# Selective scan: units of 4 states by 32 channels, with replicas of delta and u taken from SBUF

## The diff under test

A unit becomes 32 channels by 4 states. A phase goes over two of the four blocks of channels with the four sets of states, then over the other two. Delta and u of a block are replicated by four transfers from SBUF to SBUF, each to every fourth row. B and C are projected as 32 rows; B is split in a high and a low part and replicated for a set by a matmul into PSUM, once for two units, and C's rows go to HBM and come back by broadcasting transfers, as does B for GpSimd's units. The steps are placed anew.

```diff
+    SL = 4
+    CH = P // SL
+    SETS = S // SL
+    BLOCKS = D // CH
+    PAIR = 2 * SETS
...
+    def place(s):
+        k = s % GROUPS
+        return s // GROUPS, k % PAIR // 2, 2 * (k // PAIR) + k % 2
...
+            def store_bc(b, d):
+                after(sp, bc_ready, HALVES * (2 * b + d + 1))
+                sp.dma_start(bc_rows[d], bc[2 * S * d:2 * S * (d + 1), :]).then_inc(bc_stored, 16)
+            def spread_block(rep, source, g, loaded):
+                for r in range(SL):
+                    sp.dma_start(rep[r:P:SL, g, :], source[g * CH:(g + 1) * CH, :]).then_inc(loaded[g], 16)
+            def spread_set(rep, slot, d, row, loaded):
+                sp.dma_start(rep[:, slot, :], bc_rows[d, row:row + SL, :].unsqueeze(0).to_broadcast([CH, SL, L]))\
+                    .then_inc(loaded[slot], 16)
+            def load_first_blocks(b, d):
+                after(sp, delta_ready, 2 * b + d + 1)
+                for g in range(2):
+                    spread_block(d_rep, delta, g, d_rep_loaded)
+            def load_first_u(b, d):
                 after(sp, u_ready, 2 * b + d + 1)
-                sp.dma_start(u_rows[d], pos[P - P // QUADS:P, :]).then_inc(u_stored, 16)
+                for g in range(2):
+                    spread_block(u_rep, u, g, u_rep_loaded)
...
+            def load_sets(phase, d, t):
+                after(sp, ch_ready, GROUPS * (phase - 1) + GROUPS - PAIR + 2 * t + 2)
+                spread_set(C_rep, t, d, S + t * SL, C_rep_loaded)
+                if t % 2 == 0:
+                    spread_set(B_sb, t // 2, d, (t + 1) * SL, B_sb_loaded)
...
             def decay_half(b, s, k):
-                g = group(s % GROUPS)
-                after(act, d_rep_loaded[s % ND], 16 * (UNITS // ND * b + s // ND + 1))
+                d, t, g = place(s)
+                if t == 0:
+                    after(act, d_rep_loaded[g], 16 * SL * (2 * b + d + 1))
...
-                elif step == "B":
-                    act.copy(B_rep[arg][:, cols(half)], src[:]).then_inc(B_ready, 1)
-                elif step == "C":
-                    act.copy(C_rep[arg][:, cols(half)], src[:]).then_inc(C_ready, 1)
+                elif step == "BC":
+                    rows = slice(4 * S * arg + 2 * S, 4 * S * (arg + 1))
+                    act.copy(bc_parts[rows, cols(half)], src[rows, :]).then_inc(bc_ready, 1)
...
+            def high_bc(b, arg, half, bank):
+                after(act, bc_full, HALVES * (2 * b + arg) + half + 1)
+                after(act, B_rep_ready, UNITS // 2 * b + GROUPS // 2 * (arg - 1))
+                rows = slice(4 * S * arg, 4 * S * arg + 2 * S)
+                act.copy(bc_parts[rows, cols(half)], work[bank][rows, :])
+                after(act, bc_stored, 16 * (2 * b + arg - 1))
+                rows = slice(2 * S * arg, 2 * S * (arg + 1))
+                act.copy(bc[rows, cols(half)], work[bank][rows, :])\
+                    .then_inc(bc_high_ready, 1)
...
-            def high_u(phase):
-                after(act, u_ready, phase + 1)
-                after(act, u_stacked, 64 * phase)
-                act.copy(u_hi[:], pos[:]).then_inc(u_hi_ready, 1)
...
             def delta_times_x(b, d):
-                dve.tensor_tensor(pos[:], delta[:], xnT[:], ALU.mult).then_inc(u_ready, 1)
-            def low_u(phase):
-                after(dve, u_hi_ready, phase + 1)
-                dve.tensor_tensor(u_lo[:], pos[:], u_hi[:].bitcast(F32), ALU.subtract).then_inc(u_lo_ready, 1)
+                for g in range(BLOCKS):
+                    after(dve, u_rep_loaded[g], 16 * SL * (2 * b + d))
+                dve.tensor_tensor(u[:], delta[:], xnT[:], ALU.mult).then_inc(u_ready, 1)
             def input_term(b, s):
-                after(dve, u_rep_ready, by_vector(b, s) + 1)
+                d, t, g = place(s)
+                if t == 0:
+                    after(dve, u_rep_loaded[g], 16 * SL * (2 * b + d + 1))
+                if s % 2 == 0:
+                    after(dve, B_rep_ready, UNITS // 2 * b + s // 2 + 1)
-                dve.tensor_tensor(h[:, s % NH, :], u_rep[:], B_rep[s // GROUPS][:], ALU.mult).then_inc(bx_ready, 1)
+                dve.tensor_tensor(h[:, s % NH, :], u_rep[:, g, :], B_rep[:], ALU.mult).then_inc(bx_ready, 1)
...
+            def replicate_B(b, s):
+                d, t, g = place(s)
+                rows = slice(4 * S * d, 4 * S * (d + 1))
                 if s % GROUPS == 0:
-                    after(pe, u_stacked, 64 * (2 * b + d + 1))
+                    after(pe, bc_ready, HALVES * (2 * b + d + 1))
                 after(pe, bx_ready, by_vector(b, s))
                 for half in range(HALVES):
+                    last = pe.matmul(B_rep[:, cols(half)], select[rows, t, :], bc_parts[rows, cols(half)],
                                      start=True, stop=True)
...
-                    if not on_gpsimd(s) and ((now and s < UNITS) or (following and s >= UNITS)):
-                        replicate_u(*((i, s) if s < UNITS else (i + 1, s - UNITS)))
+                    if s % 2 == 0 and ((now and s < UNITS) or (following and s >= UNITS)):
+                        replicate_B(*((i, s) if s < UNITS else (i + 1, s - UNITS)))
```

More of the change, by code:

```diff
@@ L52, in build_scan_and_gate, with last_use @@
     assert D == P and F == BANK and HALVES == 2 and GROUPS == 16
-    assert NB > 2 and UNITS % NCG == 0 and UNITS % NH == 0 and QUADS == SHARE
-    def group(k):
-        return PER_Q * (k % QUADS) + k // QUADS
+    assert NB > 2 and UNITS % NCG == 0 and UNITS % NH == 0 and QUADS == SHARE == BLOCKS == SETS
+    def place(s):
+        k = s % GROUPS
+        return s // GROUPS, k % PAIR // 2, 2 * (k // PAIR) + k % 2
+    def last_use(g):
+        return PAIR * (g // 2) + PAIR - 2 + g % 2
     def on_gpsimd(s):
@@ L77, in build_scan_and_gate @@
     body = [
-        (0, (9, 9, 9, 10), "net1", 2, 0), (0, (10, 10, 10, 10), "net1", 3, 0), (0, (11, 11, 12, 12), "net2", 0, 0),
+        (0, (9, 9, 9, 9), "net1", 2, 0), (0, (10, 10, 10, 10), "net1", 3, 0), (0, (11, 11, 12, 12), "net2", 0, 0),
         (0, (13, 14), "net0", 1, 1), (0, (14, 15), "net0", 0, 1), (0, (15, 16), "net0", 2, 1), (0, (16, 17), "net0", 3, 1),
-        (1, (17,), "turn", 0, 0), (1, (18,), "turn", 0, 1), (1, (18,), "delta", 0, 0), (1, (19,), "delta", 0, 1),
-        (0, (20, 20, 20, 20), "net1", 0, 1), (0, (21, 21, 21, 21), "net1", 1, 1), (0, (21, 21, 22, 22), "net1", 2, 1),
@@ L82, in build_scan_and_gate @@
[L82 to L85, removed]
+        (1, (17,), "turn", 0, 0), (1, (17,), "turn", 0, 1), (1, (18,), "delta", 0, 0), (1, (19,), "delta", 0, 1),
+        (0, (20, 20, 20, 20), "net1", 0, 1), (0, (21, 21, 21, 21), "net1", 1, 1), (1, (21, 22), "BC", 0, 0),
@@ L93, in build_scan_and_gate @@
[L93 to L99, removed]
+        statistics=9, u_1=10, aggregate=10, rough_rstd=11, inverse=11, normalise=(13, 16),
@@ L100, in build_scan_and_gate @@
+        exp_0=20, small_0=21, constants=21, store_bc_0=24, log1p_0=23, softplus_0=24, u_0=27, silu=28,
+        gate_y=U + 3, exp_1=U + 4, small_1=U + 5, skip_term=U + 6, softplus_1=U + 8, store_bc_1=U + 8)
+    start = [(1, {"net0": tuple(min(u, UNITS - 2) for u in units), "BC": (25, 25) if units[0] < U else units}
+              .get(step, units), step, arg, half) for ahead, units, step, arg, half in body if ahead == 1]
+    start.sort(key=lambda part: part[1][0])
     end = [step for step in body if step[0] == 0]
@@ L153, in build_scan_and_gate @@
         delta = sb("delta", [D, L])
-        delta_rows = nc.dram_tensor("delta_rows", [2, D, L], F32).ap()
-        d_rep = sb("d_rep", [P, ND, L])
         pos = sb("pos", [D, L])
[L157 to L164, removed]
+        u = sb("u", [D, L])
+        bc = sb("bc", [P, L])
+        bc_rows = nc.dram_tensor("bc_rows", [2, 2 * S, L], F32).ap()
+        bc_parts = sb("bc_parts", [P, L], F32R)
+        d_rep = sb("d_rep", [P, BLOCKS, L])
+        u_rep = sb("u_rep", [P, BLOCKS, L])
+        B_sb = sb("B_sb", [P, SETS // 2, L])
+        C_rep = sb("C_rep", [P, SETS, L])
         h = sb("h", [P, NH, L])
@@ L172, in build_scan_and_gate @@
         dt_sb = first[:, 4 * D:4 * D + 2 * R].rearrange("p (d r) -> p d r", d=2)
-        a_nat = first[0:GROUPS, 5 * D:7 * D].rearrange("g (d p) -> g d p", d=2)
         second = h[:, NH - 2, :]
-        a_sc = second[0:GROUPS, 0:2 * P].rearrange("g (d p) -> g d p", d=2)
+        a_nat = second[0:BLOCKS, 0:2 * CH * S].rearrange("g (d n) -> g d n", d=2)
+        third = h[:, NH - 3, :]
+        a_sc = third[0:BLOCKS, 0:2 * CH * S].rearrange("g (d t p) -> g d t p", d=2, t=SETS)
         k_in = ch[:, NCG - 1, :].bitcast(U8)
@@ L219, in build_scan_and_gate @@
         u_ready = sem("u_ready")
[L220 to L228, removed]
+        bc_stored = sem("bc_stored")
+        d_rep_loaded = [sem(f"d_rep_loaded{n}") for n in range(BLOCKS)]
+        u_rep_loaded = [sem(f"u_rep_loaded{n}") for n in range(BLOCKS)]
+        B_sb_loaded = [sem(f"B_sb_loaded{n}") for n in range(SETS // 2)]
```

(199 more changed lines are left out.)

95 lines of the change are left out of this document (33 added, 62 removed).

## The program it belongs to

```python
xn = layernorm(x)
# one direction; the other runs over the reversed sequence with its own weights
dbc = einsum('bld,nd->bln', xn, x_proj_w)
delta, Bm, Cm = split(dbc, [32, 48])
delta = softplus(einsum('blr,dr->bld', delta, dt_proj_w) + dt_proj_b)
deltaA = exp(delta[..., None] * A)                    # A = -exp(A_log), 128 x 16
BX = delta[..., None] * Bm[:, :, None, :] * xn[..., None]
hs[l] = deltaA[l] * hs[l-1] + BX[l]                   # the scan over l
y = einsum('blds,bls->bld', hs, Cm) + Dp * xn
# both directions summed
g = silu(ffn(xn))                                     # 256 -> 512 -> 512 -> 128
out = x + (y_forward + y_backward) * g
```

## Where the time went without the edit

| | before |
|---|---|
| time, median of 3 | 1060.7 us (1060.67 to 1066.37) |
| the profiled execution's own time | 1058.5 us |
| its span in the profile | 1056.7 us |
| VectorE (DVE) busy | 88% |
| GpSimd (POOL) busy | 80% |
| TensorE (PE) busy | 73% |
| ScalarE (ACT) busy | 64% |
| DMA moved | 208.40 MB, 197 GB/s on average |

### Profiler output for the unedited kernel

One profiled execution on the slowest core, in us unless ns is written; L12 is line 12 of the kernel. 1 busy time (PEld: TensorE's weight loads), 2 busy tenths in 40 slices (PEclk: granted clock), 3 DMA queues, 4 the chain that ended last, 5 costly groups with the idle time before them and its releaser, 6 DMA issues.

```text
span 1056.7 us, 11945 instructions
## 1 busy us (share of the span) xinstructions
PE 768.9 (73%) x2698; PEld 356.5 (34%) x2698; DVE 935.0 (88%) x942; ACT 679.0 (64%) x1077; POOL 850.4 (80%) x400
## 2 busy tenths in 40 slices
PE   3667777858686886768777786786877858687765
PEld 1233433424233342333324242342433424233331
DVE  4499899898999899898988989979899898999984
ACT  3566866576764776658766577646767476764652
POOL 2198897888987898868988789786897788988985
PEclk9888887978979698888889888888888978979886
DMA  2798969798797988879889886978969897798971
GB/s 62 173 223 212 223 176 230 196 220 203 183 236 189 221 194 198 203 200 236 204 187 215 209 211 167 236 186 205 211 175 229 197 214 183 182 233 211 232 186 40
DMA packets 82225, 208.40 MB, mean 197 GB/s; under 512 B 9088, under 2 KB 34592, under 8 KB 82208
## 3 DMA queue, kind: packets, MB, share of 16 engines
q1 hardware_dynamic: 82208, 208.22, 82.2%
HBM read 176.74 MB, written 14.68 MB: 181 GB/s over the span
## 4 chain that ended last, share of the span: by engine, by line
issue 43%; POOL 27%; PE 9%; DMA 7%; ACT 5%; DVE 4%; SPq 4%; POOLq 1%; DVEq 0%; ACTq 0%
POOL ch L476 17%; DMA u_sb<-u_rows 6%; POOL h L466 5%; PE work L904 3%; POOL small L451 3%; DVE h L787 2%; SPq L323 2%; PE work L925 2%; ACT decay L526 2%; POOL delta L458 2%; DMA d_rep<-delta_rows 1%; ACT L571 1%; SPq L357 1%; PE work L908 1%; POOLq L24 1%
## 5 line engine op out<-in xcount | busy, mean ns | idle before, releaser
L476 POOL TENSOR_TENSOR ch<-h,C_rep 128x1024 f32<-128x1024 f32 x256 | 613.8, 2405 | 152.4 <-DVE h L787 150.9
L787 DVE TENSOR_TENSOR_SCAN h<-decay,h 128x512 f32<-128x512 f32 x512 | 612.5, 1236 | 36.0 <-ACT decay L526 32.1
L526 ACT ACTIVATE decay<-d_rep,neg_A 128x512 f32<-128x512 f32 x512 | 347.6, 689 | 233.6 <-DVE h L787 193.7
L872 PE MATMUL u_rep<-u_stack,spread 128*128 128x512 f32 x384 | 175.9, 544 | 148.8 <-DVE h L765 130.9
L765 DVE TENSOR_TENSOR h<-u_rep,B_rep 128x1024 f32<-128x1024 f32 x192 | 231.4, 1205 | 33.6 <-PE u_rep L872 30.5
L466 POOL TENSOR_TENSOR h<-u_sb,B_rep 128x1024 f32<-128x1024 f32 x64 | 159.3, 2490 | 35.3 <-DMA u_sb<-u_rows 35.3
L872 PEld LDWEIGHTS u_rep<-u_stack,spread 128*128 128x128 f32 x384 | 72.5, 217 | 268.6 <-DVE h L765 213.8
L882 PE MATMUL y<-ch,gather 128*32 128x512 f32 x1024 | 145.6, 694 | 7.4 <-POOL ch L476 7.4
L918 PE MATMUL work<-h_hi,w 128*128 128x512 f32 x256 | 112.4, 439 | 1.7 <-ACT pos L543 1.7
L918 PE MATMUL work<-h_lo,w 128*128 128x512 f32 x256 | 105.0, 410 | 0.0
L925 PE MATMUL work<-h,w 128*128 128x512 f32 x128 | 71.8, 689 | 21.4 <-DVE small L745 21.4
(11 more groups left out here) (93 smaller groups left out, 681.0 us busy)
## 6 DMA issues: line engine op xcount, KB each, us to landing
d_rep<-delta_rows SPq DMA_DIRECT2D x256, 512.0 KB, 6.2
u_sb<-u_rows SPq DMA_DIRECT2D x64, 512.0 KB, 6.9
delta_rows<-delta SPq DMA_DIRECT2D x16, 512.0 KB, 3.6
u_stack<-u_hi SPq DMA_DIRECT2D x32, 256.0 KB, 6.0
u_stack<-u_lo SPq DMA_DIRECT2D x32, 256.0 KB, 4.4
x_in<-in_x SPq DMA_DIRECT2D x8, 512.0 KB, 5.2
x_res<-in_x SPq DMA_DIRECT2D x8, 512.0 KB, 5.6
out<-x_res SPq DMA_DIRECT2D x16, 256.0 KB, 2.3
```

Of the source, the lines that this page charges most:

```text
L476: pool.tensor_tensor(ch[:, s % NCG, :], h[:, s % NH, :], C_rep[s // GROUPS][:], ALU.mult)\
L526: act.activation(decay[:, k, :], d_rep[:, s % ND, steps(s, k)[1]], ACT.Exp, scale=neg_A[:, s // GROUPS, g:g + 1])\
L787: dve.tensor_tensor_scan(into, a, into, initial, ALU.mult, ALU.add).then_inc(scanned[k], 1)
L872: last = pe.matmul(u_rep[:, cols(half)], sel, stack[d][:, t, cols(half)], start=True, stop=True)
```

## A guess before measuring

The prediction took VectorE, busy 935.0 of 1056.7 us, to bound the kernel where the change acts. Its sum was 1060.7 - 39 (subtraction) - 20 (replica wait) + 2 (GpSimd) = 1004 us, with a range of 978 to 1040.

## Measured

The kernel now needs 0.88% more time.

| | before | after |
|---|---|---|
| median | 1061.7 us (1059.86 to 1066.64, 7 runs) | 1071.17 us (1068.91 to 1072.18, 7 runs) |
| ratio | 1 | 1.0088, 95% interval 1.0063 to 1.0112 |
| profiled execution, its span | 1058.5 us, 1056.7 us | 1070.65 us, 1068.8 us |
| DMA moved | 208.40 MB | 132.91 MB |

What follows compares the result with a forecast made beforehand.

Steps and rivals of the forecast that it cites:

- VectorE sets the pace, and work taken off TensorE gains nothing: Between 200 and 950 us VectorE has almost no slack, so only instructions taken off VectorE should shorten the span.
- The subtraction for u_lo is worth 39 us: Deleting VectorE's subtraction that makes u_lo saves 1.88 us plus 0.57 us of waiting in each of 16 phases, 39 us.
- The wait for the replica falls by 20 us, since one replica serves two units: VectorE's 30.5 us of waiting for replicated u shrinks by 20 us, as B's replica is needed half as often.
- GpSimd gives back 2 us: With GpSimd near 85% busy at a shorter span, some gain returns as waiting, put at 2 us.
- The strongest way to end slower: late landings of small transfers: Each of 16 phases waits 5.8 us for small delta and u loads: 93 us back; slower by over 1%, chance 0.10.

## Afterwards

### Why the prediction was wrong

It forecast 1004 us, in a range of 978 to 1040, and 1071.17 was measured. **The main cause of the outcome is the order of the units.** Before, four consecutive units belonged to four blocks of 32 rows of y, each written by its own block of 32 columns of the array, and the four matmuls that sum the states ran together. In the new order four consecutive units belong to two blocks, the matmuls run two by two, and a sum takes 4.25 us of TensorE on average where it took 2.28. With the four blocks put back and all else of the change kept, the kernel took 1015.87 us (ratio to before 0.9592); with two blocks alone in the kernel before, it went from 1058.7 to 1084.5 us. In both runs the sums of two blocks land in the wrong rows of y, so they price the order and are no kernels to use; an order of units that gives four blocks in a row with right sums was not tried.

The Trainium skill says of this, in "TensorEngine Tiling (Array Packing)", section "Key Properties": "Different tiles can execute LdWeights and Matmul in parallel". The traces agree, a tile here being a block of 32 columns: the same 1024 recorded instructions take 145.6 us of busy time in four blocks and 272.1 in two.

- *VectorE sets the pace, and work taken off TensorE gains nothing.* This was the step that failed, by what it left out: the sums over the states stay in the changed kernel, and the forecast had no term for them, though the new order of units made their 145.6 us of TensorE 272.1 and cost some 55 us of the kernel's time. That VectorE is busy most of the time was read rightly (935.0 of 1056.7 us), but TensorE runs its queue in order, and 73% busy does not say that it has time where VectorE needs it. The prediction looked at which matmuls vanish and never at what the new order does to those that stay. Work added to TensorE fell ahead of the replica of B: VectorE's wait for it became 72.0 us where that for replicated u had been 30.5, and fell to 23.8 with the four blocks put back.
- *The subtraction for u_lo is worth 39 us.* The instruction went, but taken alone the term was mis-sized. Left out by itself in the kernel before, it gave 19.5 us; by the trace VectorE reached TensorE's replicas sooner and waited for them instead, 57.6 us in place of 30.5. So its worth seems to hang on how soon the replicas come, which is read from the traces and not tried alone.
- *The wait for the replica falls by 20 us, since one replica serves two units.* The sign was wrong in the whole change: it rose by 41.5 us. With four blocks it was 23.8 us, 19.6 of them in the opening, so in the loop the wait all but went (4.2 us) once the sums were out of its way; over the whole run it is 6.7 us less than before, not 20.
- *GpSimd gives back 2 us.* After the opening VectorE's waits name TensorE and ScalarE, not GpSimd. The wait of 12.4 us for GpSimd's product in the softplus, which VectorE had in the kernel before, is gone.
- *The strongest way to end slower: late landings of small transfers* (93 us more; added to 1004 that is 1097 and not the 1095 it states). It did not happen. The decay waited 38.0 us in all for transfers of delta before; after, VectorE and ScalarE wait for no transfer of a replica, and GpSimd for one, in the opening. The kernel did end slower, by 0.9%, but for another reason.
- *The opening* was not in the sum. The first scan starts 7.4 us later: 2.6 us is copies that reorder A, now eight small ones (3.56 us in place of 1.00), and the rest is the first replica of B behind four net steps. Between 30 and 52 us TensorE had a granted clock of 0.50, the lower level of 1.2 GHz, against 0.92 before. In both kernels it had stood idle ahead of this work (7.46 us ahead of the weight load at 28.59 us, 8.08 us ahead of that at 26.70 before) and began it at 0.50. Before, it then ran matmuls without a gap from 26.7 to 33.0 us, and its clock was 0.96 between 30 and 32; after, gaps of 0.8 to 1.1 us stood between its matmuls, and it stayed at 0.50 until 58 us. What the clock alone costs here no run shows. Half of the net steps moved out of the way brought the start back by 6.3 us and the time by 3 us at most, within what the runs can tell. What this delay would be worth with the sums repaired was not tried; with the four blocks the first scan came as late (52.7 us), but the first product with the gate only 3.4 us later than in the kernel before.

With the sums in four blocks the ratio is 0.9592, a gain of 43 us where 57 was forecast, so most of the forecast gain was there and was eaten by the one thing that was not counted. By the traces, the subtraction's 30.1 us of work and 12.8 us of waits are gone there, and the wait for the replica fell by 6.7 us where 20 was forecast; that shortfall is about what is missing from the 57, though other waits moved both ways and no run parts them.

### What to carry to other kernels

When a change reorders units, ask of every instruction that stays which neighbours it will have: here the matmuls of 32 columns ran four at a time when four in a row wrote four different blocks, and two at a time when they wrote two. No count, shape or mean duration showed the loss; the busy time of the group and the grouping of its weight loads did. An engine that is busy for three quarters of the span can still set the pace if the one product that the busiest engine needs stands behind other work in its queue; read what precedes that product in the timeline. And price a removed instruction by what will be waited for next, not by its length alone: here, alone, about half of what the instruction and its waits had taken came back.

### What the runs showed of the hardware

- Matmuls with 128 rows by 32 columns over 512 fp32 elements, 1024 recorded instructions: 142 ns of busy time each in four blocks of columns, 266 ns in two (145.6 and 272.1 us divided by 1024), at granted clocks of 0.85 and 0.88 over the span. At a granted clock of 1.00 their weight loads came in groups of four and of two, both 0.43 us apart.
- VectorE's product delta * x, with both operands in SBUF, took 1.22 us in the opening with GpSimd idle, and 2.47 us at the median of its 16 executions; in the 15 others GpSimd was at work. The input product, with one operand in PSUM, took 1.19 to 1.23 us in both kernels, whichever of its two operands was the one in PSUM. The Trainium skill states in "GPSIMD Engine Reference", section "Specifications", that GpSimd's SBUF interfaces are shared with VectorE, with contention for VectorE instructions that have two SBUF inputs; the trace agrees, at twice the time.
- Replicating a block by transfers of 128 KB from SBUF to every fourth row of SBUF took 3.1 us (delta) and 3.2 us (u) from issue to landing at the median, and about 0.6 us of the queue for each issue; 75 MB less were moved in all, and the time did not follow.
